# Two halves in place of four quarters for each row tile of the streamed matrix

## The diff under test

The constant that cuts a row tile into pieces goes from 4 to 2, so that a piece is 5,000 columns and ten blocks in place of 2,500 and five. The piece that was signed and folded in the middle of an iteration falls away as a step of its own. A row tile then takes two loads, two signs, two buffers of signs and two runs of ten fold matmuls. The matmuls, the bytes loaded and the columns signed stay the same.

```diff
-PIECES = 4
+PIECES = 2
 ...
# TensorE
                 if live(t0):
                     pe.wait_ge(s_mread[p0], k0)
-                    fold(t0, p0, (0, 1))
+                    fold(t0, p0, (0,))
 ...
                     last.then_inc(s_agg, 1)
-                if live(t0):
-                    fold(t0, p0, (2,))
                 if live(t):
 
                     pe.wait_ge(s_aggc, t + 1)
 ...
                 if live(t0):
-                    fold(t0, p0, (3,))
+                    fold(t0, p0, (1,))
 ...
# ScalarE
                 if live(t0) and not first:
-                    sign(t0, k0, p0, (0, 1))
+                    sign(t0, k0, p0, (0,))
 ...
                     nc.scalar.copy(xs[:, :], xall[:, t, :]).then_inc(s_xs, 1)
-                if live(t0) and not first:
-                    sign(t0, k0, p0, (2,))
                 if live(t):
 ...
                     nc.scalar.copy(rs2[0:1, :], psA[0:1, P:2 * P]).then_inc(s_aggc, 1)
                 if live(t0) and not first:
-                    sign(t0, k0, p0, (3,))
+                    sign(t0, k0, p0, (1,))
```

## What the kernel has to compute

```python
h = item_feat @ W_item.T + b_item
b = user_feat @ W_user.T + b_user          # user_feat is x
x = layernorm(x + relu(adj @ h + b))
d = sum(adj, axis=1) ** (-0.5)
x = layernorm(x + relu((d[:, None] * adj * d[None, :]) @ x @ W1))
```

## Where the time went without the edit

| | before |
|---|---|
| median of 3 runs | 1437.76 us (1435.04 to 1438.18) |
| profiled execution, its own time | 1435.29 us |
| span of the profile | 1433.6 us |
| mean granted TensorE clock | 0.796 of full |
| busy TensorE, VectorE | 1068.5 us (75%), 1085.2 us (76%) |
| busy ScalarE, GpSimd | 865.6 us (60%), 670.7 us (47%) |
| loads of the matrix | 312 of 1,250.0 KB, median 24.8 us from issue to landing |

### Its profile

The page is one execution under the profiler, slowest core; times in us unless marked ns, Lnnn a source line. Parts: engine busy times, 40 slices in busy tenths (PEclk is TensorE's granted clock), DMA queues, the critical chain, the costliest instruction groups (busy, mean ns, idle before and its releaser), DMA issues.

```text
span 1433.6 us, 22319 instructions
## 1 busy us (share of the span) xinstructions
PE 1068.5 (75%) x5297; PEld 699.3 (49%) x5297; DVE 1085.2 (76%) x5980; ACT 865.6 (60%) x1268; POOL 670.7 (47%) x914
## 2 busy tenths in 40 slices
PE   0278888877888888778887878888787865676664
PEld 0135545454554554444554545545454555566554
DVE  0188888888888887888888788888886665777775
ACT  0597776777767676777777777777776511222221
POOL 0044444534444444444434353443434337888784
PEclk9987887897878787887888788788887565766776
DMA  9999999999999999999999999999997113333342
GB/s 349 265 409 407 408 409 409 408 411 410 410 404 404 398 387 399 370 399 379 382 395 400 366 406 402 398 399 392 395 394 252 25 25 82 95 94 94 97 97 61
DMA packets 124115, 454.65 MB, mean 317 GB/s; under 512 B 34450, under 2 KB 74852, under 8 KB 83988
## 3 DMA queue, kind: packets, MB, share of 16 engines
q1 hardware_dynamic: 59300, 410.46, 71.3%
q0 software_dynamic: 20864, 27.36, 7.7%
q10 hardware_dynamic: 43824, 15.42, 4.3%
HBM read 442.92 MB, written 10.24 MB: 316 GB/s over the span
## 4 chain that ended last, share of the span: by engine, by line
DMA 57%; POOL 11%; issue 11%; PE 9%; ACT 4%; ACTq 4%; DVE 3%; POOLq 0%; SPq 0%; DVEq 0%
DMA adj_rows<-in_adj_dram 57%; POOL G L449 8%; ACT signs L662 4%; ACTq L670 3%; PE bank L496 3%; PE bank L570 2%; PE bank L531 1%; PE bank L534 1%; POOL Gs L445 1%; POOL vix L443 1%; PE bank L520 1%; DMA G<-y_scratch,jix 1%; POOL vraw L418 0%; POOL G L422 0%; DMA G<-in_L_gnn_item_feat_dram,jix 0%
## 5 line engine op out<-in xcount | busy, mean ns | idle before, releaser
L662 ACT ACTIVATE signs<-adj_rows 128x2500 bf16<-128x2500 f32 (+1 forms) x316 | 720.7, 2281 | 133.2 <-DMA adj_rows<-in_adj_dram 128.8
L496 PE MATMUL bank<-signs,pow 128*128 128x500 bf16 (+1 forms) x1580 | 470.5, 437 | 244.0 <-ACT signs L662 200.0
L496 PEld LDWEIGHTS bank<-signs,pow 128*128 128x128 bf16 (+1 forms) x1580 | 145.2, 107 | 482.6 <-ACT signs L662 215.8
L412 POOL TENSOR_TENSOR vix<-rel,tile_base 128x3 uint32<-128x3 uint32 x79 | 15.0, 190 | 534.0 <-DVE rel L923 518.2
L418 POOL DMA_INDIRECT vraw<-in_adj_dram,vix x237 | 224.9, 949 | 74.0 <-issue 73.9
L422 POOL DMA_INDIRECT G<-in_L_gnn_item_feat_dram,jix x237 | 223.9, 945 | 72.2 <-issue 72.2
L570 PE MATMUL bank<-M,G 128*128 128x128 f32 x474 | 120.8, 382 | 84.1 <-DMA G<-y_scratch,jix 40.8
L449 POOL DMA_INDIRECT G<-y_scratch,jix x158 | 152.0, 962 | 40.0 <-issue 31.0
L570 PEld LDWEIGHTS bank<-M,G 128*128 128x128 f32 x474 | 96.9, 274 | 99.5 <-issue 57.4
L531 PE MATMUL bank<-M,G 128*128 128x128 f32 x632 | 117.9, 349 | 1.6 <-DMA G<-in_L_gnn_item_feat_dram,jix 1.6
L531 PEld LDWEIGHTS bank<-M,G 128*128 128x128 f32 x632 | 113.6, 268 | 1.8 <-issue 1.8
(11 more groups left out here) (144 smaller groups left out, 1931.8 us busy)
## 6 DMA issues: line engine op xcount, KB each, us to landing
adj_rows<-in_adj_dram SPq DMA_DIRECT2D x312, 1250.0 KB, 24.8
G<-in_L_gnn_item_feat_dram ACTq DMA_DIRECT2D x78, 64.0 KB, 7.6
y_scratch<-y ACTq DMA_DIRECT2D x78, 64.0 KB
G<-y_scratch SPq DMA_DIRECT2D x78, 64.0 KB
out_dram<-y ACTq DMA_DIRECT2D x78, 64.0 KB
vraw<-in_adj_dram,vix POOLq DMA_INDIRECT x237, 5.8
G<-in_L_gnn_item_feat_dram,jix POOLq DMA_INDIRECT x237, 6.1
G<-y_scratch,jix POOLq DMA_INDIRECT x158, 2.6
```

Source lines behind the costliest of these rows:

```text
L496: last = nc.tensor.matmul(psM[pp][:, 0:CW], pow2[0:n, blk, :], signs[p][0:n, j * CW:(j + 1) * CW], start=(blk == 0), stop=(blk == NB - 1))
L662: nc.scalar.activation(signs[p][0:n, :], adj_rows[b][0:n, p * PW:(p + 1) * PW], ACT.Sign, accum_out=sgn[b][0:n, p:p + 1]).then_inc(s_sign[ ...
```

## Measured

Slower: a run takes 16.0% more time than it did.

| | before | after |
|---|---|---|
| median | 1436.93 us (1435.04 to 1438.18, 4 runs) | 1666.51 us (1661.6 to 1669.55, 4 runs) |
| ratio | | 1.1596 (95% interval 1.1562 to 1.1629) |
| span of the profile | 1433.6 us | 1663.2 us |
| mean granted clock | 0.796 | 0.716 |
| busy TensorE, ScalarE | 1068.5, 865.6 us | 1201.5, 824.4 us |

The change costs 229.6 us. Medians are over all executions; the ratio of a run is taken against the old kernel executed beside it and leaves out the few executions in the slower state, so it can differ a little from the quotient of two medians.

The account below looks back on a forecast made before the run. The prediction took a loop of ScalarE and TensorE as the bound in place of the transfers: about 16.9 against 13.6 us a tile, 3.3 us over some 75 tiles, 247 us onto about 1,437, so 1,680 us, range 1,610 to 1,735.

Parts of the forecast that it names:

- the loop: In the matrix stream, ScalarE and TensorE wait on each other through signs, folds, aggregate and copy; forecast 14.8 to 19.8 us a tile.
- The bound moves from the transfers to the loop: Matrix stream: ScalarE and TensorE waiting on each other, about 16.9 us a tile, replaces transfers at 13.6 us as the bound.
- The rival: Matrix stream: ScalarE has more slack than sampled tiles show, transfers stay the bound, about 1,437 us; chance within 0.2% 0.03.
- The size of the loads has no part: Matrix loads: issuing fewer, larger transfers gains nothing, as they no longer set the pace.
- Nothing is signed beside the aggregate matmuls any more: Matrix stream: the third piece's sign hid beside the aggregate path; with halves none does, and TensorE idles through the first sign.
- A mixture of quick tiles of 14.8 us and longer ones of 19.8 us, the longer ones 36 to 50% by the clock of before: Matrix stream: tile time at higher and lower clock, weighted by the old granted clock of seven to eight tenths: about 16.9 us.
- its slow case: Lower-clock tile: 18.9 us, near 19.8 since the last fold and offset matmuls outlast the next first sign.
- 3.3 us over 75 tiles, 247 us: Matrix stream: added time a tile over the transfers' 13.6 us, for some 75 tiles that aggregate, 247 us in all.

## Looking back

### Why the prediction was right, and where a step missed

**The cause.** The kernel went from 1436.93 to 1666.51 us because ScalarE and TensorE came to run in turns, and the turns include work that TensorE does at the lower clock. ScalarE's second sign, 4.36 us of 5,000 columns, stands alone behind the copies of the aggregate, so TensorE idles 3.24 us in every tile. The fold behind that wait runs at a granted clock of 0.50, the lower of the two levels (1.2 of 2.4 GHz): its ten matmuls take 4.35 us in place of 2.29, and the four small offset matmuls behind it and most of the next tile's first fold are slow too. A tile took 17.07 us from 300 to 1000 us, where the transfers had allowed 13.88.

Two runs show it. With that one sign moved ahead of the copies, so that it ran beside the first fold and the aggregate matmuls, the kernel, still in halves, took 1456.6 us. With 20 unused matmuls a tile put into TensorE's two waits, those for the second and the first sign, and nothing else changed, it took 1464.0 us at 14.3 us a tile. So 202 us of the 230 come back when the clock is kept at 1.00; the other 27 us or so are left at full clock, where a tile takes 14.3 us against the 13.88 of before.

The two shares, 210 and 202 us, overlap and can't be added. The move did not rid TensorE of its long waits: in that run's trace they reached 3.7 us, a fold behind one still took 4.32 us, and the clock was 0.84. There the matrix was late again (ScalarE waited 67 times for it), so the transfers set much of the pace once more. So a long wait and a slow fold behind it don't make the loss by themselves; it takes the loop in which TensorE's slow work is waited for. The old kernel ran at 0.82 with full transfers; no run filled its waits, so what a full clock would give it stays open.

The Trainium skill, page "TensorE: Matmul & The Clock Gate", section "What's actually happening", says that "the default state is throttled, and activity releases the throttle"; its section "HAM oscillation — how this bites in real kernels" tells of a loop whose matmul bursts are cut by waits for transfers and start throttled each time. The traces agree, with a wait for ScalarE in place of one for a transfer: the clock granted in the stream (the stage that reads the matrix, here from 300 to 1000 us) was 0.70 in the changed kernel, 0.91 with the longer wait filled and 1.00 with both filled.

**The bound moves from the transfers to the loop: right.** ScalarE waited for the matrix 156 times before (128.8 us) and once after (2.3 us), and the DMA share fell from 1.00 to 0.83. The rival, that the loop had slack enough and the time would stay at about 1,437 us, is refuted by the measured 1666.51 us.

**The size of the loads has no part: right.** The prediction gave fewer, larger loads no gain as they would no longer set the pace. With the loads alone in halves the old kernel took 1431.4 us (ratio 0.9978, interval 0.9955 to 1.0001); with the loads alone put back to quarters the changed one took 1665.4 us.

**Nothing is signed beside the aggregate matmuls any more: right, but not the whole of it.** With the old kernel's quarters put into the new order it took 1471.7 us, 36 us more than before. Its pieces of 2,500 columns still overlap sign and fold, and no wait of TensorE in the stream was longer than 1.2 us; the clock stayed at 0.82. Order alone is 36 us of the 230; the rest came only with the large pieces, which make the wait of 3.24 us in the loop.

**A mixture of quick tiles of 14.8 us and longer ones of 19.8 us, the longer ones 36 to 50% by the clock of before: this step missed.** No tile was either. All took 17.07 us, each with a slow part (last fold, offsets, most of the first fold) and a quick part (aggregate). The quick tile is 14.27 us where the clock was kept up, not 14.8; a part of that is the long sign, put at 4.6 us and measured at 4.36. The forecast also let the first sign stand on the path; in the changed kernel it ends 1.3 us before TensorE gets to its fold, since last fold and offsets, 5.7 us together, outlast it. The prediction saw that only for its slow case. And the granted clock was taken from before as a weight, though it follows the new waits: with both filled it was 1.00, unfilled 0.70. The weight was loose as well: digits of 7 and 8 on the page are clocks from 0.7 to 0.9, which is 20 to 60% of the time at the lower level, not 36 to 50%. The forecast put 2.1 of its 3.3 us a tile on the lower clock (16.9 against 14.8); measured, it is 2.8 of 3.19 us (17.07 against 14.27). That 16.9 us a tile was forecast and 17.07 measured is in part luck, as these errors offset each other.

**3.3 us over 75 tiles, 247 us: somewhat too much.** Measured 3.19 us a tile in the middle of the stream and 229.6 us in all. From the first to the last copy of aggT the stretch grew from 1062.9 to 1288.6 us, by 225.7 us. So 1,680 us was forecast and 1,666.5 measured, inside 1,610 to 1,735.

### What to carry to other kernels

When pieces get larger, redraw each engine's order within one turn and ask which engine stands still, and for how long at a stretch, while the largest piece runs; a loop that two engines close is the sum of what no longer overlaps. Then ask whether TensorE's work behind such a wait is on that loop. If it is, price it at the lower clock too, and don't carry over the mean clock of the old kernel. Try issuing a long piece ahead of the copies that wait for the other engine: here that one move is worth 210 us, though it leaves TensorE's long waits in place.

### What the runs showed of the hardware

- More matmuls made the kernel quicker: 20 additional ones of 512 columns in each tile lowered the time from 1666.5 to 1464.0 us and raised the granted clock of the stream from 0.70 to 1.00.
- Waits much shorter than 3.24 us can go with the lower level as well. With only the long wait filled, TensorE's longest waits were about 1.45 us, and still tiles of 14.3 us stood among tiles of 15.9 and 17.4 us, with the slow matmuls of the slower ones in and behind the fold after that wait. With that wait filled too, the clock was 1.00.
- Long waits and slow folds don't make a kernel slow by themselves. With the second sign moved ahead of the copies, folds behind waits of up to 3.7 us still took up to 4.33 us, and that kernel took 1456.6 us; with the same slow folds on the loop it took 1666.5 us.
- The landing time of a load says nothing by itself: it was 24.8 us at the median with the queues full before, and 12.6 us in the kernel that is 16% slower.
- A sign of 5,000 columns took 4.36 us against two of 2,500 at 2.28 to 2.29 each, so merging them saved 0.2 us a pair: the signs' busy time fell from 720.7 to 688.7 us.
